# Delta stage of a two-block kernel: state summed in PSUM, rows without turns, grams three groups ahead

## What was changed

Residue, mid, state and output are now all made in the turned layout (tokens or state rows on the partitions), so that no turn is needed in the scan. The state is summed in a PSUM bank over all 32 chunks, and ScalarE copies it to SBUF after each chunk. The 64-wide sets are split: TensorE makes five sets per chunk, each 32 columns wide (Kb times state, Q times state, inverse times residue, K rows times mid, masked QK times mid). The 7 idle matmuls are gone. Grams are made three groups ahead, in chunks 1 to 3 of a group, with three buffers for the elimination; 15 columns are paired instead of 11. The projection pass turns v once per tile (new), and the finish pass reads the output as rows and loses its turn (`turn_o`). The core of the diff:

```diff
                     dve.wait_ge(beta_ready, t + 1)
-                    dve.tensor_tensor(v_out[u][:, :], silu_v[u][:, :], beta[u][:, :], ALU.mult)\
-                       .then_inc(out_ready, 1)
+                    dve.tensor_tensor(v_cols[:, :], silu_v[u][:, :], beta[u][:, :], ALU.mult)\
+                       .then_inc(v_weighed, 1)
+
+                def turn_v(t, u):
+                    dve.wait_ge(v_weighed, t + 1)
+                    dve.transpose(v_rows[u][:, :], v_cols[:, :]).then_inc(out_ready, 1)
 
...
         ak = [sb(f"ak{i}", [P, 2, NCH, CH]) for i in range(4)]
         o_buf = [sb(f"o_buf{i}", [P, NCH, CH]) for i in range(2)]
-        S = [sb(f"S{h}", [P, HB, HD]) for h in range(2)]
         ST = [sb(f"ST{h}", [P, HB, HD]) for h in range(2)]
-        rT = [sb(f"rT{h}", [P, HB, CH]) for h in range(2)]
-        r = [sb(f"r{h}", [P, HB, CH]) for h in range(2)]
...
-        idle_in, ps_idle, idle_set = sb("idle_in", [P, 512], BF16), ps("dl_idle", [P, 512]), sem("idle_set")
+        ps_rm = [ps(f"dl_rm{h}", [P, 2, 2 * HB, HD]) for h in range(2)]
+        ps_r = [ps_rm[h][:, 0, 0:HB, :] for h in range(2)]
+        ps_m = [ps_rm[h][:, 1, 0:HB, :] for h in range(2)]
+        ps_o = [ps(f"dl_o{h}", [P, 4 * HB, HD]) for h in range(2)]
+        ps_st = [ps(f"dl_st{h}", [P, 4 * HB, HD]) for h in range(2)]
 
         k_loaded, v_loaded = [sem(f"dl_k_loaded{i}") for i in range(2)], [sem(f"dl_v_loaded{i}") for i in range(2)]
+        kr_loaded = [sem(f"dl_kr_loaded{i}") for i in range(2)]
         grammed, gram_taken, lt_copied = sem("grammed"), sem("gram_taken"), sem("lt_copied")
         l_turned, eyed, solve = sem("l_turned"), sem("eyed"), [sem(f"solve{i}") for i in range(2)]
         t_ready, zeroed, passed = sem("t_ready"), sem("dl_zeroed"), sem("dl_passed")
-        read_s, rt_ready, r_ready = sem("read_s"), sem("rt_ready"), sem("r_ready")
...
 
 
-
-        ALONE_AT = {1: 3, 2: 1, 5: 3, 6: 1, 7: 1}
-        TAKE_AT = {1: 0, 3: 1, 5: 2, 7: 3}
-        PAIRS_AT = {9: 4, 10: 1, 11: 1, 13: 4, 14: 1}
-        LAST_AT = {k: (3, 1, 1)[k % 4 - 1] for k in range(16) if k % 4}
-
-
-        GRAM_PLACES = {0: (0,), 1: (1,), 2: (2,), 3: (3,)}
+        GRAM_AT = {1: (0,), 2: (1, 2), 3: (3,)}
...
@@ -1791,67 +1789,60 @@
                                                kq_in[g % 4][rows, :, 8 * quarter + i, :], start=True, stop=True)
                         mm.then_inc(grammed, 1)
 
-                def stay_awake(times):
-
-                    for _ in range(times):
-                        pe.matmul(ps_idle[:, :], idle_in[:, 0:P], idle_in[:, :], start=True, stop=True)
+                def products(h, c, out, stationary, moving, start):
+
+                    for b in range(HB):
+                        n = (HB * h + b) * CG + c
+                        for rows in heads():
+                            mm = pe.matmul(out[rows, b, :], stationary[rows, n, :], moving[rows, b, :],
+                                           start=start and b == 0, stop=b == HB - 1, skip_group_check=True)
+                    return mm
 
...
+                            if not first:
                                 wait_before_product(pe, passed, o_copied, at[h] - 1)
-                            for b in range(HB):
-                                n = (HB * h + b) * CG + c
-                                for rows in heads():
-                                    mm = pe.matmul(ps_s[h][rows, b, 0:64], ST[h][rows, b, :], kq_in[g % 4][rows, :, n, :],
-                                                   start=(b == 0), stop=False, skip_group_check=True)
-                            mm.then_inc(read_s, 1)
-                        while_waiting(2 * c)
+                            products(h, c, ps_o[h], kq[:, 1, :, :], ST[h], True)\
+                                .then_inc(read_q, 1)
+                        if g + 3 < GROUPS and c in GRAM_AT:
+                            gram(g + 3, GRAM_AT[c])
                         if c == 0:
                             pe.wait_ge(t_ready, g + 1)
+                            pe.wait_ge(kr_loaded[g % 2], 16 * (g // 2 + 1))
                         for h in range(2):
                             wait_before_product(pe, passed, r_ready, at[h] + 1)
-                            for b in range(HB):
-                                n = (HB * h + b) * CG + c
-                                for rows in heads():
-                                    mm = pe.matmul(ps_m[h][rows, b, :], tt[g % 2][rows, n, :], r[h][rows, b, :],
-                                                   start=True, stop=True)
-                            mm.then_inc(mid_done, 1)
-                        stay_awake(2)
+                            products(h, c, ps_m[h], inverse, r[h], True)\
+                                .then_inc(mid_done, 1)
                         for h in range(2):
                             wait_before_product(pe, passed, mid_ready, at[h] + 1)
-                            for b in range(HB):
-                                n = (HB * h + b) * CG + c
-                                for rows in heads():
-                                    mm = pe.matmul(ps_s[h][rows, b, 32:96], mid[h][rows, b, :], ak[g % 4][rows, :, n, :],
-                                                   start=False, stop=(b == HB - 1), skip_group_check=True)
-                            mm.then_inc(out_done, 1)
-                        while_waiting(2 * c + 1)
-
-                pe.wait_ge(idle_set, 1)
-                gram(0, range(QUARTERS))
-                gram(1, range(QUARTERS))
+                            products(h, c, ps_st[h], rows_k[:, 1, :, :], mid[h],
+                                     first).then_inc(st_done, 1)
+                        for h in range(2):
+                            products(h, c, ps_o[h], rows_k[:, 0, :, :], mid[h], False)\
+                                .then_inc(out_done, 1)
+
...
                     scan(g)
 
             @block.scalar
             def _(act):
                 def set_eye(g):
-                    if g >= 2:
...
                                 act.wait_ge(out_done, at[h] - 1)
-                            act.activation(mid[h][:, :, :], ps_m[h][:, :, :], ACT.Copy).then_inc(mid_ready, 1)
+                            act.activation(mid[h][:, :, :], ps_m[h], ACT.Copy).then_inc(mid_ready, 1)
                         for h in range(2):
-                            act.wait_ge(s_added, at[h] + 1)
+                            act.wait_ge(st_done, at[h] + 1)
+                            act.wait_ge(read_q, at[h] + 1)
+                            act.activation(ST[h][:, :, :], ps_st[h][:, 0:HB, :], ACT.Copy).then_inc(st_ready, 1)
+                        for h in range(2):
+                            act.wait_ge(out_done, at[h] + 1)
                             chunks = o_buf[g % 2][:, :, :].rearrange("p (b c) t -> p b c t", c=CG)
-                            act.activation(chunks[:, HB * h:HB * h + HB, c, :], ps_s[h][:, :, 32:64], ACT.Copy)\
+                            act.activation(chunks[:, HB * h:HB * h + HB, c, :], ps_o[h][:, 0:HB, :], ACT.Copy)\
                                .then_inc(o_copied, 1)
-                        if g + 2 < GROUPS and 2 * c + 1 in GRAM_PLACES:
-                            copy_gram(g + 2, GRAM_PLACES[2 * c + 1])
                     act.wait_ge(o_copied, STEPS * (g + 1))
...
                         dve.wait_ge(v_loaded[g % 2], 16 * (g // 2 + 1))
                     if not (g == 0 and c == 0):
-                        dve.wait_ge(r_ready, at - 1)
                         dve.wait_ge(mid_done, at - 1)
                     v = v_in[g % 2][:, :, :].rearrange("p (b c) t -> p b c t", c=CG)[:, HB * h:HB * h + HB, c, :]
-                    dve.tensor_tensor(rT[h][:, :, :], v, ps_s[h][:, :, 0:32], ALU.subtract).then_inc(rt_ready, 1)
-                    dve.wait_ge(rt_ready, at + 1)
-                    dve.transpose(r[h][:, :, :].rearrange("p b v -> p (b v)"),
-                                  rT[h][:, :, :].rearrange("p b c -> p (b c)")).then_inc(r_ready, 1)
-
-                def update(g, c, h):
-                    at = g * STEPS + 2 * c + h
-                    dve.wait_ge(out_done, at + 1)
-                    if g == 0 and c == 0:
-                        dve.wait_ge(zeroed, 4)
-                    else:
-                        dve.wait_ge(st_ready, at - 1)
-                    dve.tensor_tensor(S[h][:, :, :], S[h][:, :, :], ps_s[h][:, :, 64:96], ALU.add)\
-                       .then_inc(s_added, 1)
-                    dve.wait_ge(s_added, at + 1)
-                    dve.transpose(ST[h][:, :, :].rearrange("p b v -> p (b v)"),
-                                  S[h][:, :, :].rearrange("p b d -> p (b d)")).then_inc(st_ready, 1)
...
 
-                    late, soon = g + 1, g + 2
-                    alone = iter(range(HALF, CH - 1))
-                    beside = iter(range(HALF))
-                    for k in range(4 * CG):
-                        if k % 4 < 2:
```

(160 more changed lines are left out.)

16 lines of the change are left out of this document (7 added, 9 removed).

## The computation

```python
def step(S, ch):                       # one chunk of a sequence, every head
    Q, K, V, bt = ch
    Kb, Vb = K * bt, V * bt
    A = I + tril(Kb @ K.T, -1)
    T = inverse(A)                     # unit lower triangular
    mid = T @ Vb - (T @ Kb) @ S.T      # = T @ (Vb - Kb @ S.T)
    O = Q @ S.T + tril(Q @ K.T) @ mid
    S_new = S + mid.T @ K
    return S_new, O
o = o * rsqrt(mean(o * o, axis=-1) + EPS) * rms_w ; o = o @ Wo
```

## Baseline

| What | Value |
|---|---|
| Time, median of 3 (range) | 1558.77 us (1558.32 to 1561.0) |
| Time of the profiled execution | 1559.36 us |
| Its span | 1557.4 us |
| PE / DVE / ACT / POOL busy, share of the span | 84% / 84% / 57% / 12% |
| Delta pass: first gram product, first residue, last turn of an inverse | 990.5, 1038.1, 1285.6 us |
| VectorE busy in 1140 to 1180 and 1260 to 1300 us | 30.71 and 28.79 of 40 us |
| TensorE clock granted in the same two stretches | 0.87 and 0.96 |
| Projection, 870 to 910 us: PE busy, VectorE busy | 38.76 and 35.40 of 40 us |
| Finish, 1400 to 1440 us: PE busy, VectorE busy | 34.12 and 38.82 of 40 us |
| Instruction queue of the DMA, 1037 to 1305 us | 60 packets, 0.98 MB |

### Its profile

The page is one execution under the profiler, slowest core; times in us unless marked ns, Lnnn a source line. Parts: engine busy times, 40 slices in busy tenths (PEclk is TensorE's granted clock), DMA queues, the critical chain, the costliest instruction groups (busy, mean ns, idle before and its releaser), DMA issues. The chain is left out here.

```text
span 1557.4 us, 37714 instructions
## 1 busy us (share of the span) xinstructions
PE 1303.1 (84%) x13479; PEld 994.2 (64%) x13575; DVE 1304.7 (84%) x2872; ACT 887.2 (57%) x1651; POOL 182.9 (12%) x114
## 2 busy tenths in 40 slices
PE   4899979999999999999969998336666676788887
PEld 3676656777777777777757776324445444566666
DVE  7776469999999999999968898288778783999996
ACT  3664258777777777778757776112122111666664
POOL 3340001100000000000022222100000000221121
PEclk7899989999999999999979999569899898899998
DMA  9000024444444443444404555612222001011110
GB/s 243 3 1 3 7 71 118 118 117 124 121 122 120 121 119 122 118 114 122 119 18 136 155 151 158 227 54 85 85 84 85 31 31 64 27 61 61 61 61 21
DMA packets 122267, 142.31 MB, mean 91 GB/s; under 512 B 8769, under 2 KB 78753, under 8 KB 121121
## 3 DMA queue, kind: packets, MB, share of 16 engines
q1 hardware_dynamic: 118720, 135.50, 29.6%
q10 hardware_dynamic: 3424, 5.10, 0.9%
HBM read 106.49 MB, written 34.08 MB: 90 GB/s over the span
## 5 line engine op out<-in xcount | busy, mean ns | idle before, releaser
L1225 ACT ACTIVATE glu_a<-moe_a,b1s 128x512 f32<-128x512 f32 x256 | 176.3, 689 | 120.7 <-DVE a_lo L1302 67.1
L1278 DVE TENSOR_TENSOR glu_a<-glu_a,gate_row 128x512 f32<-128x512 f32 x256 | 174.3, 681 | 0.0
L1123 PE MATMUL moe_a<-x_hi,w_hi 128*128 128x512 f32 x256 | 129.5, 506 | 5.2 <-DVE w_lo L1287 5.2
L1302 DVE TENSOR_TENSOR a_lo<-glu_a,a_hi 128x512 fp32r<-128x512 f32 x192 | 130.5, 680 | 1.4 <-PE moe_y L1153 1.4
L1201 ACT ACTIVATE a_hi<-glu_a 128x512 fp32r<-128x512 f32 x192 | 120.4, 627 | 2.2 <-DVE glu_a L1278 2.0
L1124 PE MATMUL moe_a<-x_lo,w_hi 128*128 128x512 f32 x256 | 100.8, 394 | 0.0
L1125 PE MATMUL moe_a<-x_hi,w_lo 128*128 128x512 f32 x256 | 100.7, 393 | 0.0
L1125 PE MATMUL moe_b<-x_hi,w_lo 128*128 128x512 f32 x256 | 100.5, 392 | 0.0
L1124 PE MATMUL moe_b<-x_lo,w_hi 128*128 128x512 f32 x256 | 100.4, 392 | 0.0
L1123 PE MATMUL moe_b<-x_hi,w_hi 128*128 128x512 f32 x256 | 100.3, 392 | 0.0
L1270 DVE SCALAR_TENSOR_TENSOR glu_a<-glu_a,keyT 128x512 f32<-128x512 f32 x128 | 100.1, 782 | 0.1
(11 more groups left out here) (282 smaller groups left out, 3372.2 us busy)
## 6 DMA issues: line engine op xcount, KB each, us to landing
gate_row<-gate_scratch SPq DMA_DIRECT2D x256, 256.0 KB, 3.3
kq_in<-kq_scratch SPq DMA_DIRECT2D x8, 1024.0 KB, 7.5
acc<-in_L_attn_inputs SPq DMA_DIRECT2D x8, 512.0 KB, 7.0
kq_scratch<-q_out SPq DMA_DIRECT2D x16, 256.0 KB, 2.9
xq_scratch<-qT SPq DMA_DIRECT2D x16, 256.0 KB, 2.0
v_scratch<-v_out SPq DMA_DIRECT2D x16, 256.0 KB, 2.3
k_scratch<-k_out SPq DMA_DIRECT2D x16, 256.0 KB, 2.8
k_rows_scratch<-k_rows SPq DMA_DIRECT2D x16, 256.0 KB, 3.2
```

What stands on the lines that cost most here:

```text
L1123: pe.matmul(bank[:, :], w1_hi[:, e, s, :], hi, start=True, stop=False)
L1225: act.activation(glu_a[e % 4][:, :], ps_a[u][:, :], ACT.Gelu_apprx_sigmoid, bias=w["b1"][:, 0, e:e + 1]).then_inc(a_glu, 1)
L1278: dve.tensor_tensor(a, a, gate_row[e % 4][:, :], ALU.mult).then_inc(weighted, 1)
L1302: dve.tensor_tensor(a_lo[i % 2][:, :], glu_a[e % 4][:, :], a_hi[i % 3][:, :], ALU.subtract)\
```

## A guess before measuring

The prediction took TensorE's instruction supply to bound the delta stage. Scan +104 us, opening about +4, projection about +2 and finish about -10 were summed to +100; it predicted 1655 us, range 1580 to 1700.

## Measured

The kernel now needs 5.8% more time.

The changed kernel took 1648.71 us (median of 4, 1647.43 to 1653.77), the kernel before 1558.55 us on the same chip (1555.04 to 1561.0): 1.0584 times as long, with a 95% interval of 1.0563 to 1.0604. The forecast was 1655 us, 1580 to 1700.

The account below looks back on a forecast made before the run.

Parts of the forecast that it names:

- the mechanism that the forecast named: Delta stage: TensorE's written-out stream halts on issue after every 125 or so matmuls with weight loads, a period near 3.9 us.
- one reading of two halts: Kernel before, delta stage: 2.3 us run and 1.56 halt, later 3.03 and 0.71; so the period is fixed, not the halt.
- The forecast's way to the other side: Scan: halt fixed at 0.8 to 0.9 us, scan ends near 262 us, kernel about 1545 us; chance of faster 0.17.
- The scan: Delta stage: 63 stretches become 92 as matmuls rise from 7,900 to 11,520; at 4.1 us each 378 us, 104 more.
- the two periods that the forecast weighed: Scan after the change, 92 stretches: 359 us at 3.9 us each or 400 at 4.35; 4.1 was taken.
- The 4.35: Scan of the kernel before: us per stretch, over 63 stretches of 7,900 matmuls.
- The projection: Projection: the turn of v, 16 x 0.7 us on VectorE beside a TensorE nearly full, about +2 us.
- The opening of the delta pass: Ahead of the scan: a third group of gram products and columns, about +4 us.
- The finish pass: Finish, VectorE over 95% busy: 16 turns of 0.705 us go, about -10 us.

## Review

### Why the prediction was right, and which terms were off

**The main cause: TensorE's instruction supply.** In the delta pass the program is written out, and TensorE gets its instructions in blocks of 16 KB (60 packets, 0.98 MB, in 240 us of the changed kernel), which hold about 127 matmuls and their weight loads; a block comes every 3.8 to 4.0 us on average. The change splits the two 64-column sets of each chunk into four of 32 columns, so a chunk has 320 matmuls instead of 199 (idle ones counted). The scan, from the first product with an inverse to the first product of the finish pass, so needed about 90 blocks where it had needed 62, and took 363.5 us where it had taken 278.5. A set counts by its matmuls and not by its width. This is the mechanism that the forecast named: about 125 matmuls in each 3.9 us or so, whatever they are. Splitting those sets alone in the kernel before, and nothing else, took it from 1554.9 to 1649.4 us; the whole change took it from 1558.6 to 1648.7. Taking 15/16 of one of the five sets out of the changed kernel gave 1589.6 us, 59 less, where the execution of those products was worth 26; a sixth set of two-column products that nothing reads cost 49 us, where its execution was worth 27 at most.

The forecast rested on one reading of two halts in the kernel before: the run before one was 2.3 us and the halt 1.56, before the other 3.03 and 0.71, so the sum is what stays. That was right. (It told the second from the first as having no loads in flight; the first had none either, for in 1158 to 1172 us the DMA moved 4 packets of instructions and nothing else.) With idle matmuls put back into the changed kernel, a run of 3.51 us was followed by a halt of 0.23 and one of 2.28 by 2.04, and the time stayed at 1651.5 us. Nor were the two halts a lucky pair: over 78 stretches of the changed kernel, those of 4.8 us and more left out, runs of 1.93, 2.24 and 2.79 us on average had halts of 1.87, 1.74 and 1.22 behind them, so that the periods were 3.79, 3.99 and 4.01. The forecast's way to the other side, halts of a fixed 0.8 to 0.9 us, a scan ending near 262 us by TensorE and 1545 us in all, did not come: as the runs became shorter, to about 2 us, most halts grew to between 1.2 and 2.2 us. Nor do its terms give 262: 160 sets of 0.82 us and 92 halts, with 20 gram quarters at the 1.09 us that they took before, add up to 227 to 236 us, and the rest was not named. The Trainium skill, "Runtime: NRT & Kernel Launch", section "Instruction fetch mechanics", says that each engine's instructions are refilled in 16 KiB blocks of 256 by the sequencer's own DMA queue, the next block being fetched while the present one runs. The packets of 16 KB in the instruction queue and the halt that shrinks as the run grows agree with that. The same section has it that "The cost of crossing a 16 KiB boundary is one DMA tail-bump, mostly hidden." That does not hold here, and the measurement decides: it was hidden only where the engine needed nearly 4 us or more for a block, as in the run of 3.51 us above, and in the changed kernel 1.2 to 2.2 us of most periods stood open.

**What the change won on VectorE was real and worth nothing in the scan.** VectorE's busy time in 1060 to 1300 us fell from 187.7 to 112.0 us, and went into waiting: between 1040 and 1410 us VectorE stood 172.9 us in front of the residues, 169.5 of them for TensorE.

**The clock fell, and was not the cause.** Without the idle matmuls of 512 columns the granted clock went from 0.91 to 0.51 in 1060 to 1300 us. With full-width idle matmuls put back it was 0.75, and the time 2.8 us more, within the measurement's interval. A faster TensorE only waits longer for the next block: with the idle matmuls, where the granted clock reached 1.00, short stretches ran 1.37 us on average and halted 2.28, against 1.93 and 1.87 at 0.50 in the changed kernel.

**Terms that were off.** The scan was forecast at +104 us, as 92 stretches of 4.1 us; it measured +85.0. The stretches were 90.4 of 3.94 us, with 7.2 us of waiting for a load behind them: the low one of the two periods that the forecast weighed, 3.9 and 4.35, was the right one. The 4.35, which measures 4.40 without the last wait, held waits of TensorE for VectorE that the change removed, 16.4 us in the scan or at most 0.27 a stretch; the rest of the difference is not accounted for. The projection was forecast at +2 us, since TensorE looked nearly full there (38.76 of 40 us) and the new turn of v is VectorE's; it measured +7.4. TensorE's rows overlap, as the timeline of PE after shows (start, us, operation):

```profile
973.33 0.40 PE L1619 MATMUL prj<-nT_lo,conv_hi 128*128 128x512 f32 x1
973.56 0.39 PE L1620 MATMUL prj<-nT_hi,conv_lo 128*128 128x512 f32 x1
```

A matmul of 0.40 us starts 0.23 us after the last, so a full row is no full engine. VectorE, busy 35.40 of 40 us before, seems to set the pace: its step that splits the turned input, once a tile, ran from 799.4 to 956.1 us before and from 798.8 to 963.6 after, 15 tiles of 10.45 and 10.99 us, 0.54 more for a turn of 0.71. No run took this turn out alone, so the cause of these 7.4 us is argued and not shown. The opening of the delta pass, with a third group of grams, was forecast at +4 and took 5.3. The finish pass, where a turn of 0.705 us left each of 16 tiles on a VectorE busy 97% of the time, was forecast at -10 and gave 9.5. The errors went both ways: 19 us too much in the scan, about 7 too little elsewhere, so that the sum of the terms, +100, stood against +88.2. That 1655 us, with the chance of other outcomes weighed in, lay only 6 us above the time is partly luck; the mechanism is not.

### What to carry to other kernels

Where a written-out stream of small matmuls halts at "issue" in the middle of a set, compare two halts that follow runs of different length: if run and halt add up to the same, count instructions, not columns or busy time, and expect each further 127 matmuls with their loads to cost most of a period. Here they cost 3.9 us each where 1,920 were taken out of the changed kernel, and 3.0 to 3.1 where 2,048 narrow ones were added to it and where the sets were split in the kernel before. There, a product half as wide made twice is dearer, and the layout that saved VectorE work at the price of more matmuls lost. Before crediting an engine as the bound by its busy share, see whether its rows overlap.

### What the runs showed that was not expected

The width of a 32x32 product of 32-bit data mattered little below 32 columns: in the changed kernel, at a granted clock of 0.50, the next set started 0.86 us after a set of 32 columns, and in the kernel with the sixth set, at the same clock, 0.84 after one of two columns. The clock did matter to the runs themselves: 127 matmuls of 32 columns took 1.93 us at 0.50 and 1.35 at 1.00, and a gram quarter, 64 columns wide, 1.94 us in the changed kernel and 1.09 before, where the clock was at its upper level. In the scan the halts took most of the difference up.

The transfer of a block is short beside its period. Instructions of the changed kernel on the DMA, 1378 to 1386 us in 40 slices of 0.2 us (GB/s; then the queue's packets):

```profile
GB/s 0 0 0 0 0 0 0 0 0 0 0 0 0 82 0 0 0 0 0 0 0 0 0 0 0 0 0 0 0 0 0 0 0 82 0 0 0 0 0 0
...
q8 instruction: 2, 0.03, 1.9%
```

In the four stretches from 1379.50 to 1395.03 us one packet each was moved, within a slice of 0.2 us, 1.1 to 1.7 us after the run began and 2.2 to 2.6 us before the next run began. What fills the time behind the packet no record shows.

The periods are not all alike: most lie between 3.3 and 4.5 us, and one us more of run goes with 0.8 to 1.0 us less of halt in each of the six kernels. While the next group was being loaded single halts were longer, up to 4.09 us in the changed kernel and 4.70 in that with a sixth set. Why a block takes 3.8 to 4.0 us when nothing else moves, and whether a looped stream would be free of it, was not tried.
